# Expert up-products with the weights stationary, copied per tile to a fixed place

### What does this kernel compute?

```python
# layer 0, expert part (T tokens x H = 256; E = 16, F = 128)
g = jax.nn.silu(jnp.einsum('th,efh->tef', x, w1_e))
u = jnp.einsum('th,efh->tef', x, w3_e)
routed = jnp.einsum('tef,ehf,te->th', g * u, w2_e, combine)
...
# layer 1, expert part (D = 256, F = 512, E = 8, K = 2)
h1 = jnp.einsum('bsd,efd->bsef', x, W1)
h2 = jnp.einsum('bsd,efd->bsef', x, W2)
hidden = jax.nn.silu(h1) * h2
expert_out = jnp.einsum('bsef,edf->bsed', hidden, W3)
...
return jnp.einsum('bse,bsed->bsd', gating, expert_out)
```

### Which lines change?

The up-products swap their operands: a 128x128 block of the expert's weights is stationary and the turned input rows move, 128 columns for each block. The blocks' address must not depend on a register, so the expert's up-weights are first copied to a fixed buffer of two slots (`held`): by ScalarE alone in layer 1, one half each by ScalarE and VectorE in layer 0. The result has hidden units on the partitions and rows along the free axis, which is the form that the down-product takes as stationary operand. The transposes of the hidden rows and ScalarE's copy of them are gone. The gate, one number per row, no longer fits that form; ScalarE applies it as the scale of the copy of the down-product's result, which was VectorE's plain copy before. In layer 1 `held` is laid over the buffer of the turned stream, `xnT`. Layer 1 has two result banks for the down-product instead of one, and rows are loaded seven tiles ahead in layer 0 instead of eight.

```diff
-        hid = sb("hid", [P, 2, f])
-        hidT = sb("hidT", [P, 2, f])
+        hid = sb("hid", [P, 3, f])
+        held = xnT if xnT is not None else sb("held", [P, 2, KD * 2 * f])
+        held_at = lambda r, c, at, w: held[:, r, c * 2 * f + at:c * 2 * f + at + w]
+        halves = not sorted_rows
...
-        h_ps = ps("h_ps")
-        d_ps = [ps("d0"), ps("d1")] if UB == 1 else [ps("d0")] * 2
-        RD = 2 if UB == 1 else 1
+        d_ps = [ps("d0"), ps("d1")]
...
 # ScalarE
-                    act.wait_ge(s_hid, n - XR + 1)
+                    act.wait_ge(s_yk, n - XR + 1)
...
+                    if s.inside(nt):
+                        e = act.value_load(etab[0:1, ds(s.n, 1)], min_val=0, max_val=e_n - 1)
+                        act.wait_ge(s_w, e * 32 + 32)
+                        reached(act, s_up, s, 2)
+                        for c in range(1 if halves else KD):
+                            ins = nc.scalar.activation(held_at(s.slot(2), c, 0, 2 * f), wup[:, c, ds(e * (2 * f), 2 * f)], ACT.Copy)
+                        ins.then_inc(s_wa, 1)
...
-                    b = s.back(2)
-                    if b.inside(nt):
-                        reached(act, s_ht, b)
-                        reached(act, s_dn, b, 2)
-                        nc.scalar.activation(hidT[:, b.slot(2), :], h_ps[:, 0:f], ACT.Copy).then_inc(s_hk, 1)
+                    c = s.back(3)
+                    if c.inside(nt):
+                        reached(act, s_dn, c)
+                        landed(act, s_y, c, YR)
+                        nc.scalar.activation(y[:, c.slot(YR), :], d_ps[c.slot(2)][:, 0:D], ACT.Copy,
+                                             scale=gate_of(c.n)).then_inc(s_yk, 1)
...
 # VectorE
+                    if halves and s.inside(nt):
+                        e = dve.value_load(etab[0:1, ds(s.n, 1)], min_val=0, max_val=e_n - 1)
+                        dve.wait_ge(s_w, e * 32 + 32)
+                        v.tensor_copy(held_at(s.slot(2), 1, 0, 2 * f), wup[:, 1, ds(e * (2 * f), 2 * f)]).then_inc(s_wd, 1)
...
-                        v.scalar_tensor_tensor(hid[:, a.slot(2), :], sil[:, a.slot(2), :],
-                                               gate_of(a.n), second,
-                                               ALU.mult, ALU.mult).then_inc(s_hid, 1)
-                    c = s.back(3)
-                    if c.inside(nt):
-                        reached(dve, s_dn, c)
-                        landed(dve, s_y, c, YR)
-                        v.tensor_copy(y[:, c.slot(YR), :], d_ps[c.slot(2)][:, 0:D]).then_inc(s_yk, 1)
+                        v.tensor_tensor(hid[:, a.slot(3), :], sil[:, a.slot(2), :], second, ALU.mult).then_inc(s_hid, 1)
...
 # TensorE
-                        for b in range(UB):
-                            width = 2 * f // UB
+                        for b in range(2 * FC):
+                            at = b * P % GT
                             for c in range(KD):
-                                ins = nc.tensor.matmul(u_ps[a.slot(2)][b][:, 0:width], xgT[:, a.slot(2), c, :],
-                                                       wup[:, c, ds(e * (2 * f) + b * width, width)],
+                                ins = nc.tensor.matmul(u_ps[a.slot(2)][b * P // GT][:, at:at + P],
+                                                       held_at(a.slot(2), c, b * P, P), xgT[:, a.slot(2), c, :],
                                                        start=c == 0, stop=c == KD - 1)
                         ins.then_inc(s_up, 1)
-                    b = s.back(2)
-                    if b.inside(nt):
-                        reached(pe, s_hk, b, 1)
-                        reached(pe, s_hid, b)
-                        for c in range(FC):
-                            ins = nc.tensor.transpose(h_ps[:, c * P:(c + 1) * P], hid[:, b.slot(2), c * P:(c + 1) * P], k["ident"][:])
-                        ins.then_inc(s_ht, 1)
                     d = s.back(3)
                     if d.inside(nt):
                         e = expert(d)
...
```

More of the change, by code:

```diff
@@ L1215, in expert_loads, with expert_phase @@
     return load
-def expert_phase(nc, sem, tag, k, rows, lists, by_slot, etab, wup, wdown, e_n, f, nt, y_dram, load, s_first=None, beside=None):
+def expert_phase(nc, sem, tag, k, rows, lists, by_slot, etab, wup, wdown, e_n, f, nt, y_dram, load, s_first=None, beside=None, xnT=None):
     ctx = ExitStack()
@@ L1231, in expert_phase @@
         XR, LAG, YR = 12 if sorted_rows else 6, 3 if sorted_rows else 7, 6 if sorted_rows else 4
-        AHEAD = 8
+        AHEAD = 7
         source, aimed, gate = lists or (None, None, None)
@@ L1251, in expert_phase @@
         s_y = [sem.lasting(f"{tag}y_scattered{n}") for n in range(YR)]
-        s_xt, s_xk, s_up, s_sil, s_hid, s_ht, s_hk, s_dn, s_yk = (sem(tag + n) for n in (
-            "x_turned", "x_kept", "up_done", "silu_done", "hidden", "hidden_turned", "hidden_kept",
-            "down_done", "y_kept"))
+        s_wa, s_wd = sem(tag + "up_held_by_scalar"), sem(tag + "up_held_by_vector")
+        s_xt, s_xk, s_up, s_sil, s_hid, s_dn, s_yk = (sem(tag + n) for n in (
+            "x_turned", "x_kept", "up_done", "silu_done", "hidden", "down_done", "y_kept"))
         with nc.Block() as block:
@@ L1364, in step @@
                         reached(dve, s_sil, a)
-                        reached(dve, s_ht, a, 2)
-                        second = u_ps[a.slot(2)][UB - 1][:, f * (2 - UB):f * (3 - UB)] if UB == 1 else u_ps[a.slot(2)][1][:, 0:f]
-                        v.scalar_tensor_tensor(hid[:, a.slot(2), :], sil[:, a.slot(2), :],
-                                               gate_of(a.n), second,
-                                               ALU.mult, ALU.mult).then_inc(s_hid, 1)
-                    c = s.back(3)
-                    if c.inside(nt):
-                        reached(dve, s_dn, c)
-                        landed(dve, s_y, c, YR)
-                        v.tensor_copy(y[:, c.slot(YR), :], d_ps[c.slot(2)][:, 0:D]).then_inc(s_yk, 1)
+                        reached(dve, s_dn, a, 3)
+                        second = u_ps[a.slot(2)][UB - 1][:, f * (2 - UB):f * (3 - UB)]
+                        v.tensor_tensor(hid[:, a.slot(3), :], sil[:, a.slot(2), :], second, ALU.mult).then_inc(s_hid, 1)
                 if beside:
@@ L1380, in _ @@
             def _(pe):
-                held = {}
                 def expert(s):
-                    if s.n not in held:
-                        held[s.n] = pe.value_load(etab[0:1, ds(s.n, 1)], min_val=0, max_val=e_n - 1)
-                    return held[s.n]
+                    return pe.value_load(etab[0:1, ds(s.n, 1)], min_val=0, max_val=e_n - 1)
                 def step(s):
@@ L1397, in step @@
                     if a.inside(nt):
-                        e = expert(a)
-                        pe.wait_ge(s_w, e * 32 + 32)
+                        reached(pe, s_wa, a)
+                        if halves:
+                            reached(pe, s_wd, a)
                         reached(pe, s_xk, a)
                         reached(pe, s_hid, a, 2)
-                        for b in range(UB):
-                            width = 2 * f // UB
+                        for b in range(2 * FC):
+                            at = b * P % GT
                             for c in range(KD):
-                                ins = nc.tensor.matmul(u_ps[a.slot(2)][b][:, 0:width], xgT[:, a.slot(2), c, :],
-                                                       wup[:, c, ds(e * (2 * f) + b * width, width)],
+                                ins = nc.tensor.matmul(u_ps[a.slot(2)][b * P // GT][:, at:at + P],
+                                                       held_at(a.slot(2), c, b * P, P), xgT[:, a.slot(2), c, :],
                                                        start=c == 0, stop=c == KD - 1)
                         ins.then_inc(s_up, 1)
-                    b = s.back(2)
-                    if b.inside(nt):
-                        reached(pe, s_hk, b, 1)
-                        reached(pe, s_hid, b)
-                        for c in range(FC):
-                            ins = nc.tensor.transpose(h_ps[:, c * P:(c + 1) * P], hid[:, b.slot(2), c * P:(c + 1) * P], k["ident"][:])
-                        ins.then_inc(s_ht, 1)
                     d = s.back(3)
@@ L1418, in step @@
                         e = expert(d)
-                        reached(pe, s_hk, d)
-                        reached(pe, s_yk, d, RD)
+                        pe.wait_ge(s_w, e * 32 + 32)
+                        reached(pe, s_hid, d)
+                        reached(pe, s_yk, d, 2)
                         for c in range(FC):
-                            ins = nc.tensor.matmul(d_ps[d.slot(2)][:, 0:D], hidT[:, d.slot(2), c * P:(c + 1) * P],
+                            ins = nc.tensor.matmul(d_ps[d.slot(2)][:, 0:D], hid[:, d.slot(3), c * P:(c + 1) * P],
```

(2 more changed lines are left out.)

### What did one profiled run look like?

One profiled execution on the slowest core, in us unless ns is written; L12 is line 12 of the kernel. 1 busy time (PEld: TensorE's weight loads), 2 busy tenths in 40 slices (PEclk: granted clock), 3 DMA queues, 4 the chain that ended last, 5 costly groups with the idle time before them and its releaser, 6 DMA issues. The chain is left out here.

```text
span 2378.5 us, 40732 instructions
## 1 busy us (share of the span) xinstructions
PE 2186.9 (92%) x12292; PEld 1587.3 (67%) x12292; DVE 1596.0 (67%) x3508; ACT 1187.8 (50%) x2671; POOL 1425.0 (60%) x1272
## 2 busy tenths in 40 slices
PE   4879999999999999999999989998688779999997
PEld 2446777777777777777777767776344656666665
DVE  4778888888888888888888745665777732222222
ACT  2456777777777777777777622222132331111111
POOL 1326777777777777777777756776634114444443
PEclk9989999999999999999999999999789899999999
DMA  9854445554454544445455368663630055222221
GB/s 325 312 131 129 143 142 148 147 151 143 134 145 145 160 140 141 138 146 152 143 151 138 103 190 269 215 190 120 237 115 1 1 183 161 46 47 43 44 44 20
DMA packets 193827, 329.02 MB, mean 138 GB/s; under 512 B 49235, under 2 KB 135508, under 8 KB 193364
## 3 DMA queue, kind: packets, MB, share of 16 engines
q1 hardware_dynamic: 137220, 232.12, 32.6%
q0 software_dynamic: 26880, 53.64, 8.8%
q10 hardware_dynamic: 29520, 40.66, 5.3%
HBM read 240.46 MB, written 86.79 MB: 138 GB/s over the span
## 5 line engine op out<-in xcount | busy, mean ns | idle before, releaser
L1014 DVE SCALAR_TENSOR_TENSOR m_cv<-m_hp,conv,m_cv 128x256 f32<-128x256 f32 x864 | 416.5, 482 | 112.2 <-ACT m_cv L913 91.0
L1405 PE MATMUL e_u<-wup,e_xgT 128*128 x1152 | 421.1, 498 | 8.3 <-issue 4.2
L1343 ACT ACTIVATE e_sil<-e_u 128x128 f32<-128x128 f32 (+1 forms) x216 | 83.0, 384 | 551.8 <-PE e_u L1405 519.9
L840 POOL TENSOR_TENSOR m_er<-m_er,m_cT 128x1024 f32<-128x1024 f32 x128 | 302.1, 2360 | 45.5 <-DVE m_ar L1021 45.5
L951 ACT ACTIVATE m_ar<-m_ar,m_ta 128x128 f32<-128x128 f32 x1024 | 318.9, 391 | 0.8
L1102 PE MATMUL m_hp<-xnT,wpj 128*128 128x259 f32 x1152 | 305.5, 388 | 7.5 <-PEq L145 4.5
L1405 PEld LDWEIGHTS e_u<-wup,e_xgT 128*128 128x128 f32 x1152 | 203.2, 191 | 140.0 <-issue 128.6
L1110 PE MATMUL m_gp<-xnT,wpj 128*128 128x256 f32 x1024 | 268.8, 384 | 11.2 <-ACT m_gT L931 11.2
L1102 PEld LDWEIGHTS m_hp<-xnT,wpj 128*128 128x128 f32 x1152 | 214.9, 193 | 68.8 <-issue 29.1
L1300 POOL DMA_INDIRECT out<-e_y,target x72 | 113.0, 1570 | 228.9 <-DVE e_y L1374 202.3
L847 POOL TENSOR_TENSOR m_hdd<-m_hdt,m_tb 128x512 f32<-128x512 f32 x128 | 131.0, 1043 | 193.5 <-DVE m_hdt L1029 193.5
(11 more groups left out here) (313 smaller groups left out, 3951.6 us busy)
## 6 DMA issues: line engine op xcount, KB each, us to landing
m_ar<-acum_rows_dram SPq DMA_DIRECT2D x512, 128.0 KB, 3.7
m_er<-eacum_rows_dram SPq DMA_DIRECT2D x128, 512.0 KB
rows_by_slot<-blank_rows ACTq DMA_DIRECT2D x1, 18576.0 KB, 81.7
e_xg<-rows_by_slot ACTq DMA_DIRECT2D x132, 129.0 KB
m_xrow<-xn_rows SPq DMA_DIRECT2D x32, 512.0 KB
b_work<-y_rows SPq DMA_DIRECT2D x16, 1024.0 KB, 7.0
wup<-in_w SPq DMA_DIRECT2D x8, 1024.0 KB
wpj<-in_w_proj SPq DMA_DIRECT2D x1, 4352.0 KB, 23.7
```

Of the source, the lines that this page charges most:

```text
L840: g.tensor_tensor(er[:, t], er[:, t], middle(cT[:, t * P:(t + 1) * P], HQ), ALU.mult).then_inc(scaled.sem, 1)
L1014: v_.scalar_tensor_tensor(o, hp[n % 2][:, j:j + BLK], conv[:, c, j:j + 1], o, ALU.mult, ALU.add).then_inc(tapped.sem, 1)
L1405: ins = nc.tensor.matmul(u_ps[a.slot(2)][b][:, 0:width], xgT[:, a.slot(2), c, :], wup[:, c, ds(e * (2 * f) + b * width, width)], start=c = ...
```

### How fast was the old version?

| | before |
|---|---|
| time, median of 3 runs | 2373.49 us |
| the profiled execution: time, span | 2380.25 us, 2378.5 us |
| mean granted TensorE clock | 0.974 |
| TensorE busy, whole span | 2186.9 us (92%) |
| VectorE, ScalarE, GpSimd busy | 1596.0, 1187.8, 1425.0 us |
| up-products L1405: busy, instructions | 421.1 us, 1152 |
| hidden transposes L1414: busy, instructions | 82.8 us, 432 |
| down-products L1422: busy, instructions | 222.9 us, 864 |

### What was predicted before the run?

TensorE was taken to bound both expert stages. From 2373 us, 28 us in layer 1 and 19 us in layer 0 were subtracted for 2326 us, 8 times in 10 between 2296 and 2354.

### What happened to the run time?

The edit hardly moved the run time (-0.19%).

| | before | after |
|---|---|---|
| time, median of 20 runs | 2374.19 us (2372.15 to 2378.6) | 2369.84 us (2365.84 to 2373.17) |
| the profiled execution: time, span | 2380.25, 2378.5 us | 2367.46, 2365.7 us |
| ScalarE busy in the span | 1187.8 us | 1383.8 us |
| load of the stationary operand (PEld), busy | 1587.3 us | 1726.5 us |

The ratio after to before is 0.9981, with the interval 0.9975 to 0.9987: 4.5 us faster (0.0019 x 2374.19), where 48 us had been forecast. The time lies outside the forecast's range, above it.

The account below looks back on a forecast made before the run.

Parts of the forecast that it names:

- TensorE bounds layer 1, and its transposes' 0.44 us a tile go: Layer 1's expert stage: TensorE has no gaps, so dropping hidden transposes saves 0.35 to 0.44 us per tile.
- costs about the same, at most 0.1 us more: Layer 1's up-product: 32 short instructions take 3.5 us against 3.43 for the 8 replaced.
- another stage's product of 16 matmuls in 1.95 us: The bridge's product, 128 moving columns and fresh weights, taken as nearest row for short up-products: 0.11 us apart.
- ScalarE was busy 48 and VectorE 130 of 200 us, so both should keep up with 1.75 us per tile: Layer 0's expert stage: both engines, given the copies and the result, should keep pace with TensorE.
- 19 us of gain in layer 0: Layer 0's expert stage: a transpose and the register wait go, taken as 0.13 us for 144 tiles.
- who copies what: Weight copies: ScalarE in layer 1; in layer 0 ScalarE gets the weight copy, VectorE a copy for a copy.
- TensorE no longer waits for its register ahead of the up-product: Layer 0: the wait for the expert's register between input transposes and up-product goes, part of 0.13 us per tile.
- the 28: Layer 1's expert stage: about 28 us gained over 72 tiles, from 0.35 to 0.44 us per tile.
- slower short products at 0.134 us: Up-products: 4.3 us in layer 1, 0.2 us more in layer 0, total about 2415 us; chance of slower 0.09.
- little slack: Layer 0's ScalarE and VectorE: room left at 1.75 us per tile once they read the table and wait; no size.

### Why the prediction missed

**The main cause.** The change gained about 20 us in layer 1 and gave about 17 us back in layer 0. With layer 1's stage alone changed the kernel took 2355.78 us against 2374.02 (ratio 0.9916); with layer 0's alone it took 2391.27 us (ratio 1.0071). Layer 0's loss came from ScalarE's serial queue. Between the result copy of one tile and the weight copies of the next stood the issue of a row load (0.33 us) and the read of the tile's expert from a table with its register operations (0.29 + 0.21 us), 1.14 us with the gaps between them, then copies of 0.72 us; TensorE waited 34.9 us in the stage for those copies. With the read left out (every tile copying expert 0's weights) the kernel took 2325.13 us; with the same read moved ahead of the result copy, and nothing left out, 2336.68 us, 33 us less than the changed kernel's 2369.84.

**Held: TensorE bounds layer 1, and its transposes' 0.44 us a tile go.** The tile went from 5.82 to 5.52 us with TensorE still without a gap. Second result bank, copies of weights and scatters hid behind it.

**Mis-sized: the up-product of layer 1 "costs about the same, at most 0.1 us more".** It went from 3.43 to 3.57 us, 0.14 more. The forecast had taken 0.11 us a matmul from another stage's product of 16 matmuls in 1.95 us; unrounded that is (1.95 - 0.28) / 15 = 0.111, and 32 of these are 3.56 us. The term was 0.30 us a tile, 22 us over 72 tiles, not 28; the run with that stage alone gave 20.

**Failed: "ScalarE was busy 48 and VectorE 130 of 200 us, so both should keep up with 1.75 us per tile".** This is the step that broke the forecast. It took room on an engine from its busy share. The busy share counts neither table reads nor register operations nor the issue of DMAs, and it says nothing of order. After the change ScalarE was busy for 134 of 200 us and was nevertheless what TensorE waited for. The forecast's 19 us of gain in layer 0 became 17 us of loss, 36 of the 44 us between forecast and result (2369.84 - 2326). What it should have added up is one round: from the end of a down-product at 1604.53 us, which ScalarE's queue waits for ahead of the result copy, over row load, read and copies to the up-product at 1606.54 and the end of the down-product behind it at 1608.20 (1607.53 + 0.67). That is 3.67 us for two tiles, 1.84 a tile where nothing else comes between, and the stage ran at 1.91.

**Also wrong, without being the cause: who copies what.** The forecast gave VectorE a part of layer 0's copies; the flag is the other way round, and ScalarE does them alone there. With the copies shared out as the forecast had them, the kernel took 2368.72 us, no better. In its trace the first 87 us of the stage held 47 tiles instead of 44. Then four of VectorE's copies of weights, each beside a GpSimd addition, took 3.1 us instead of 0.35 and TensorE waited 2.6 us each time. So the shared copies had a price of their own, which the forecast did not name either.

**Right, but of no use: TensorE no longer waits for its register ahead of the up-product.** Those gaps, 23.8 us in layer 0, are gone. With the read out of ScalarE's line the gain shows: 1.59 us a tile without it and 1.68 with it moved, against 1.81 to 1.86 in two profiles of the old stage. That the kernel without the read took 2325.13 us, beside a forecast of 2326, is a coincidence: its layer 0 gained more than the 19 us of the forecast and its layer 1 less than the 28.

**The strongest way to the other side, slower short products at 0.134 us,** did not happen: 0.112 us in layer 1 (3.57 / 32). The danger lay on ScalarE, which the forecast called "little slack" and didn't price.

### What carries over to other kernels?

Before work is moved to an engine that looks idle, write down its whole program for one round, with reads of tables, register operations and DMA issues, and add up the line from the last signal that it takes to the signal that it gives; a busy share of 24% left no room here for 0.5 us of such instructions in the wrong place. Read a register's value where the engine would wait anyway, before the wait and not behind it. An instruction that is moved ahead takes its time from what now stands behind it: with the row load's issue moved too, ahead of the result copy, the kernel was 11 us slower than with the read alone moved. A releaser that a trace names is to be checked against the program's order before a cause is built on it.

### What did the runs show of the hardware?

The read of one integer from SBUF into a register took about 0.29 us on ScalarE, 0.30 on TensorE and 0.32 on VectorE (with three readers), with 0.17 to 0.27 us of register operations behind it. With three engines reading the same table ScalarE's median was 372 ns and its longest 1022. The number of readers is not all of it: with two readers and the row load's issue right behind the read the median was 339 ns, with two and the read in the other places 288 and 294.

A VectorE copy from SBUF to SBUF (128x256) that took 0.35 us as a rule took 3.06 to 3.12 us the four times that it began 0.6 us ahead of a GpSimd addition of 2.3 us in SBUF. VectorE instructions that read PSUM kept their 0.29 to 0.43 us beside the same addition.

A float32 product of a 128x128 weight block with 128 moving columns, with its own load, came every 0.112 us (3.57 us / 32), at a granted clock of 1.00, which is 2.4 GHz. With 512 columns it was 0.429 us (3.43 / 8): four times the columns at 3.8 times the time, so 128 columns with a load for each cost 4 ns more than a quarter of 512 columns did. The loads were busy for 286 of 300 us beside a TensorE busy for all 300:

```profile
2000.00:2300.00 300.00, 300.00 (x2281) 285.99 (x2281) 98.90 (x164) 115.70 (x164) 155.44 (x112) 1.00 0.31 51
```

The Trainium skill, "TensorE: Matmul & The Clock Gate", section Back-to-back issue gap, gives N/2.4 + 2.5 ns for a single matmul of N columns, 56 ns for 128, and 81 ns for a sustained stream of loads and matmuls. Twice 56 is 112 ns, which agrees with the spacing here if a float32 instruction counts as two passes over its columns (0.429 us for 512 columns is 2.01 cycles a column); twice 81 would be 162 ns, and no stretch of this stage shows that.
